# Slot-wise row one-hots on VectorE, later row numbers, a bank of their own for the centred weights, and two chunks of x rows by indirect transfers

**Profiler page.** One profiled execution on the slowest core, in us unless ns is written; L12 is line 12 of the kernel. 1 busy time (PEld: TensorE's weight loads), 2 busy tenths in 40 slices (PEclk: granted clock), 3 DMA queues, 4 the chain that ended last, 5 costly groups with the idle time before them and its releaser, 6 DMA issues.

```text
span 59.7 us, 1537 instructions
## 1 busy us (share of the span) xinstructions
PE 42.9 (72%) x563; PEld 36.9 (62%) x563; DVE 40.0 (67%) x155; ACT 27.2 (46%) x63; POOL 13.0 (22%) x26
## 2 busy tenths in 40 slices
PE   0001298899799999999999979969979899920000
PEld 0000275777589979659898848959769699910000
DVE  3967979699996008370329936966698549999620
ACT  0720667956991896402484327791760083000100
POOL 1930000762777677400000040000000000000000
PEclk9999999999999999999999999999999999999555
DMA  0574994011122113210000000000000430000033
GB/s 0 150 170 94 357 337 82 5 44 44 38 55 49 44 44 66 44 33 0 0 0 0 0 11 5 0 0 0 0 11 0 98 78 0 11 0 11 0 93 89
DMA packets 4617, 3.08 MB, mean 52 GB/s; under 512 B 2016, under 2 KB 3808, under 8 KB 4608
## 3 DMA queue, kind: packets, MB, share of 16 engines
q1 hardware_dynamic: 3488, 2.30, 13.4%
q0 software_dynamic: 320, 0.66, 4.6%
q10 hardware_dynamic: 800, 0.00, 0.7%
HBM read 2.43 MB, written 0.26 MB: 45 GB/s over the span
## 4 chain that ended last, share of the span: by engine, by line
DVE 43%; PE 27%; DMA 10%; ACT 6%; issue 6%; SPq 1%; DVEq 1%; ACTq 0%
DMA x_parts<-in_x 10%; DVE colhot L1010 9%; PE bank L611 6%; PE bank L632 5%; PE bank L762 3%; ACT h_parts L467 2%; DVE st L1142 2%; DVE x1n L1248 2%; DVE held L994 2%; PE bank L811 2%; DVE vals L1227 2%; DVE zmax L1215 2%; DVE zmax_f L1212 2%; DVE rowhot L999 2%; PE bank L652 1%
## 5 line engine op out<-in xcount | busy, mean ns | idle before, releaser
L347 POOL DMA_INDIRECT edge<-in_L_gnn_edge_table,eidx x10 | 10.0, 1002 | 11.0 <-DVE eidx L1018 8.5
L611 PE MATMUL bank<-x_parts,colhot 128*128 128x128 bf16 x120 | 8.2, 219 | 0.0
L611 PEld LDWEIGHTS bank<-x_parts,colhot 128*128 128x128 f16 x120 | 7.5, 98 | 0.3
L811 PE MATMUL bank<-h_parts,colhot 128*128 128x128 bf16 x120 | 7.6, 218 | 0.0
L811 PEld LDWEIGHTS bank<-h_parts,colhot 128*128 128x128 f16 x120 | 7.1, 96 | 0.2
L1010 DVE TENSOR_TENSOR colhot<-bank,slot_mid 128x512 f16<-128x512 f32 x8 | 5.3, 680 | 0.0
L577 PE MATMUL bank<-rowhot,posm 128*128 128x128 f16 (+1 forms) x48 | 4.1, 227 | 0.5 <-DVE colhot L1010 0.4
L536 PE MATMUL bank<-prefix,upper 128*128 128x2 f16 x1 | 0.2, 163 | 5.8 <-DVE prefix L1031 5.8
L374 ACT ACTIVATE adj<-adj_i 128x512 f16<-128x512 int32 x4 | 2.5, 637 | 3.2 <-DMA adj_i<-in_adj 3.2
L459 ACT ACT_TABLE_LOAD x3 | 3.8, 1283 | 0.1
L400 ACT COPY xr<-bank 128x512 f32<-128x512 f32 (+1 forms) x6 | 3.3, 546 | 1.2 <-PE bank L620 1.2
(11 more groups left out here) (181 smaller groups left out, 104.8 us busy)
## 6 DMA issues: line engine op xcount, KB each, us to landing
adj_i<-in_adj SPq DMA_DIRECT2D x4, 256.0 KB, 5.7
x_parts<-in_x SPq DMA_DIRECT2D x1, 256.0 KB, 6.1
x1n<-x SPq DMA_DIRECT2D x4, 64.0 KB, 2.1
out<-out_sb SPq DMA_DIRECT2D x2, 128.0 KB, 2.1
whh_sb<-in_L_gnn_w_hh SPq DMA_DIRECT2D x1, 192.0 KB, 6.6
wih_sb<-in_L_gnn_w_ih SPq DMA_DIRECT2D x1, 192.0 KB, 6.1
edge<-in_L_gnn_edge_table,eidx POOLq DMA_INDIRECT x10, 2.8
wcat<-in_L_gnn_W SPq DMA_DIRECT2D x1, 64.0 KB, 6.3
```

The lines of the kernel that those rows point to most:

```text
L347: nc.gpsimd.indirect_dma_start(out=edge[:, c], out_offset=None, in_=edge_table, in_offset=bass.IndirectOffsetOnAxis(ap=eidx[:, c:c + 1], a ...
L611: nc.tensor.matmul(x_bank[k % 2][:, i * P:(i + 1) * P], cols_at(jb, c), x3[:, s, jb], start=(jb == 0 and s == 0), stop=(jb == Q - 1 and s ...
L811: mm = nc.tensor.matmul(hg_at(c), cols_at(jb, c), h3[:, s, jb], start=(g == 0 and s == 0 and c % 4 == 0 and jb == 0), stop=False, skip_gro ...
```

**Starting point.**

| what | value |
|---|---|
| time, median of 3 runs | 62.68 us (62.23 to 62.79) |
| profiled execution: its time, its span | 61.39 us, 59.7 us |
| busy: PE, DVE, ACT, POOL | 42.9, 40.0, 27.2, 13.0 us |
| chain that ended last: DVE, PE, DMA | 43%, 27%, 10% |
| granted TensorE clock, mean | 0.96 |
| 12 matmuls of one `source_rows` in the chain | 0.69 to 0.71 us |
| DMA: packets, bytes, mean rate | 4617, 3.08 MB, 52 GB/s |

**Reference program.**

```python
# N = 512 nodes, H = 128 features, 4 heads of 32; adj is a sparse 0/1 matrix, T the edge table (512*512 rows of 128)
def gnn0(x, adj, T, w_ih, w_hh, b_ih, b_hh):
    agg = einsum('ij,jh,ijh->ih', adj, x, T.reshape(n, n, h))
    gi = agg @ w_ih.T + b_ih;  gh = x @ w_hh.T + b_hh
    r = sigmoid(ir + hr);  z = sigmoid(iz + hz);  nn = tanh(in_ + r * hn)
    return (1 - z) * nn + z * x
def gnn1(x, adj, W, a):                     # graph attention, 4 heads
    h = einsum('ni,hid->hnd', x, W)
    energy = leaky_relu(s_src[:, :, None] + s_dst[:, None, :], 0.2)
    att = softmax(where(adj > 0, energy, -9e15), axis=-1)
    return einsum('hij,hjd->hid', att, h).reshape(N, 128)
x = layernorm(x + gnn0(x, ...))
x = layernorm(x + gnn1(x, ...))
```

**Change tried.** Row one-hots with slots on the partitions (`rT`) are made on VectorE by comparing a row of numbers (`row_id`) with the row number of each slot (`slot_row`); the index matmuls have two further columns, which give this row number and the column number of each slot. The twelve `target_rows` matmuls are gone. The x rows of chunks 7 and 9 come by indirect transfers of GpSimd instead of `source_rows`. The four row-number matmuls (`rrow`), the copy on ScalarE and the two operations on `newrow` stand behind the second gates. The products have an order of their own (`SUMS`), `aggregate(1)` stands before `raw_x1(0)`, and the mean of the weights goes to bank 3 behind `hidden(1)`.

```diff
--- before.py
+++ after.py
...
 IDX = ((0,), (1,), (2, 3), (8,), (4, 5), (6, 7), (9,))
-XGROUP = ((0, 1), (2, 3), (8,), (4, 5), (6, 7), (9,))
+XGROUP = ((0, 1), (2, 3), (8,), (4, 5), (6,))
+XDMA = (7, 9)
+SUMS = (0, 1, 2, 3, 8, 7, 9, 4, 5, 6)
 PAIRW = 2 * CAP + 64
...
         slot0 = sb("slot0", [P, CAP], F16)
-        jcol = sb("jcol", [P, Q], F16)
-        icol = sb("icol", [P, 1], BF16)
+        jcol = sb("jcol", [P, Q, 3], F16)
+        icol = sb("icol", [P, 2, 3], BF16)
+        row_id = sb("row_id", [P, 2 * P])
         VS = 3 * P
...
         edge = sb("edge", [P, NC, H])
-        xr = sb("xr", [P, len(XGROUP), 4, P])
+        xg = sb("xg", [P, NC, P])
+        rT = sb("rT", [P, NC + 2, P])
+        slot_row = sb("slot_row", [P, NC])
+        xidx = sb("xidx", [P, len(XDMA)], U32)
         eprod = sb("eprod", [P, NC, H])
...
 
-        def xg_at(c):
-            k = group_of(c)
-            return xr[:, k, XGROUP[k].index(c)]
-
         def rT_at(c, t):
-            k = group_of(c)
-            return xr[:, k, 2 + XGROUP[k].index(c) if c < 8 else 1 + t % 2]
+
+            return rT[:, c if c < 8 else 8 + 2 * (c - 8) + t % 2]
 
...
                                allow_small_or_imprecise_dtypes=True).then_inc(s_slotc, 1)
-            nc.gpsimd.iota(jcol[:], [[1, Q]], base=0, channel_multiplier=Q,
+            pool.wait_ge(s_rw0, 3)
+            for k in (0, 2):
+                nc.gpsimd.iota(jcol[:, :, k], [[1, Q]], base=0, channel_multiplier=Q,
+                               allow_small_or_imprecise_dtypes=True).then_inc(s_cidx, 1)
+            nc.gpsimd.iota(icol[:, :, 0], [[0, 2]], base=0, channel_multiplier=Q * N,
                            allow_small_or_imprecise_dtypes=True).then_inc(s_cidx, 1)
-            nc.gpsimd.iota(icol[:], [[0, 1]], base=0, channel_multiplier=Q * N,
+            nc.gpsimd.iota(icol[:, :, 1], [[P, 2]], base=1, channel_multiplier=1,
                            allow_small_or_imprecise_dtypes=True).then_inc(s_cidx, 1)
...
                            channel_multiplier=1, allow_small_or_imprecise_dtypes=True).then_inc(s_rw, 1)
+            nc.gpsimd.iota(row_id[:], [[1, 2 * P]], base=1, channel_multiplier=0,
+                           allow_small_or_imprecise_dtypes=True).then_inc(s_rowid, 1)
             pool.wait_ge(s_cmask, 1)
...
                         in_offset=bass.IndirectOffsetOnAxis(ap=eidx[:, c:c + 1], axis=0)).then_inc(s_edge[c], 16)
+            for k, c in enumerate(XDMA):
+                pool.wait_ge(s_xidx, k + 1)
+                nc.gpsimd.indirect_dma_start(
+                    out=xg[:, c], out_offset=None, in_=x,
+                    in_offset=bass.IndirectOffsetOnAxis(ap=xidx[:, k:k + 1], axis=0)).then_inc(s_xd[k], 16)
             pool.wait_ge(s_flag, 1)
...
                 act.wait_ge(s_xg, k + 1)
-                n = 4 * P if len(XGROUP[k]) == 2 else 3 * P
-                nc.scalar.copy(xr[:, k].rearrange("p f h -> p (f h)")[:, 0:n], x_bank[k % 2][:, 0:n]).then_inc(s_xgc, 1)
+                cs = XGROUP[k]
+                nc.scalar.copy(xg[:, cs[0]:cs[-1] + 1].rearrange("p c h -> p (c h)"), x_bank[k % 2][:, 0:len(cs) * P])\
+                    .then_inc(s_xgc, 1)
 
...
             keep_xr(0)
-            act.wait_ge(s_rrp, 1)
-            nc.scalar.copy(rrow[:, 1:VS + 1], bank[7][0:16, 0:VS]).then_inc(s_rr, 1)
             act.wait_ge(s_ihp, 1)
...
             act.wait_ge(s_wap, 1)
-            nc.scalar.copy(wa, bank[1][:, 0:2 * NH]).then_inc(s_wa, 1)
+            nc.scalar.copy(wa, bank[3][:, 0:2 * NH]).then_inc(s_wa, 1)
             keep_xr(1)
...
 
-            def gates(g):
+            def gates(g, k=None, rows=None):
                 ts = slice(2 * g, 2 * g + 2)
...
                 nc.scalar.activation(g_z[:, ts], z_ps[:, ts], ACT.Tanh, bias=bias_rz[:, 1:2], scale=0.5).then_inc(s_tz, 1)
+                if k is not None:
+                    keep_xr(k)
+                if rows is not None:
+                    rows()
                 act.wait_ge(s_npre, g + 1)
...
 
+                def keep_rows():
+                    act.wait_ge(s_rrp, 1)
+                    nc.scalar.copy(rrow[:, 1:VS + 1], bank[7][0:16, 0:VS]).then_inc(s_rr, 1)
+
                 keep_xr(2)
                 keep_agg(0)
-                gates(0)
-                keep_xr(3)
+                gates(0, 3)
                 keep_xr(4)
-                keep_xr(5)
                 act.wait_ge(s_emp, 1)
...
                 scaled_h(0, h_parts[:, 0], s_h)
-                gates(1)
+                gates(1, rows=keep_rows)
                 ready(ACT.Sqrt, 2)
...
                 for c in IDX[e]:
+                    at = idx_bank[:, 3 * c:3 * c + 3]
                     for jb in range(Q):
-                        nc.tensor.matmul(idx_bank[:, c:c + 1], cols_at(jb, c), jcol[:, jb:jb + 1],
-                                         start=(jb == 0), stop=False)
+                        nc.tensor.matmul(at, cols_at(jb, c), jcol[:, jb], start=(jb == 0), stop=False)
                     if c < 8:
-                        mm = nc.tensor.matmul(idx_bank[:, c:c + 1], rows_at(c), icol[:], start=False, stop=True)
+                        mm = nc.tensor.matmul(at, rows_at(c), icol[:, 0], start=False, stop=True)
                     else:
-                        nc.tensor.matmul(idx_bank[:, c:c + 1], tail_rows(2 * (c - 8)), icol[:], start=False, stop=False)
-                        mm = nc.tensor.matmul(idx_bank[:, c:c + 1], tail_rows(2 * (c - 8) + 1), icol[:],
-                                              start=False, stop=True)
+                        nc.tensor.matmul(at, tail_rows(2 * (c - 8)), icol[:, 0], start=False, stop=False)
+                        mm = nc.tensor.matmul(at, tail_rows(2 * (c - 8) + 1), icol[:, 1], start=False, stop=True)
                 mm.then_inc(s_idxp, 1)
...
                     for s in range(3):
-                        nc.tensor.matmul(x_bank[k % 2][:, i * P:(i + 1) * P], cols_at(jb, c), x3[:, s, jb],
-                                         start=(jb == 0 and s == 0), stop=(jb == Q - 1 and s == 2))
-
-            def target_rows(k):
-
-                cs = XGROUP[k]
-                for i in range(2):
-                    at = (len(cs) + i) * P
-                    src = rows_at(cs[i]) if len(cs) == 2 else tail_rows(2 * (cs[0] - 8) + i)
-                    mm = nc.tensor.matmul(x_bank[k % 2][:, at:at + P], src, ident16[:], start=True, stop=True)
-                mm.then_inc(s_xg, 1)
-
-            def source_features(k):
-                for c in XGROUP[k]:
-                    source_rows(c)
-                target_rows(k)
+                        mm = nc.tensor.matmul(x_bank[k % 2][:, i * P:(i + 1) * P], cols_at(jb, c), x3[:, s, jb],
+                                              start=(jb == 0 and s == 0), stop=(jb == Q - 1 and s == 2))
+                if c == XGROUP[k][-1]:
+                    mm.then_inc(s_xg, 1)
 
...
                 pe.wait_ge(s_yT, g + 1)
+                pe.wait_ge(s_wcc, 1)
                 if g == 1:
...
             source_rows(1)
-            target_rows(0)
             source_rows(2)
-            pe.wait_ge(s_idx, len(IDX))
-            pe.wait_ge(s_rw, 1)
-            for t in range(Q):
-                first = 64 * (1 - t % 2)
-                mm = nc.tensor.matmul(bank[7][0:16, first:first + CAP], row_w[:, 16 * t:16 * t + 16], rows_of(t),
-                                      start=(t == 0), stop=(t == Q - 1), skip_group_check=True)
-            mm.then_inc(s_rrp, 1)
+            source_rows(3)
             pe.wait_ge(s_wih, 32)
...
                              start=True, stop=True).then_inc(s_totp, 1)
-            source_rows(3)
-            target_rows(1)
+            source_rows(8)
+            hidden(0, bank[0], range(Q))
             pe.wait_ge(s_ihT, 1)
             pe.wait_ge(s_abd, 1)
-            nc.tensor.matmul(bank[1][:, 0:2 * NH], wT[:, 3], a_bd[:].rearrange("p k n -> p (k n)"),
+            pe.wait_ge(s_col, NC)
+            nc.tensor.matmul(bank[3][:, 0:2 * NH], wT[:, 3], a_bd[:].rearrange("p k n -> p (k n)"),
                              start=True, stop=True).then_inc(s_wap, 1)
-            source_features(2)
+            hidden(1, bank[1], range(Q))
             pe.wait_ge(s_wa, 1)
             pe.wait_ge(s_ones, 3)
-            nc.tensor.matmul(bank[1][:, 0:H + 2 * NH], part128[:], wcat[:], start=True, stop=True).then_inc(s_cmp, 1)
-            hidden(0, bank[0], range(Q))
-            pe.wait_ge(s_wcc, 1)
-            hidden(1, bank[1], range(Q))
+            nc.tensor.matmul(bank[3][:, 0:H + 2 * NH], part128[:], wcat[:], start=True, stop=True).then_inc(s_cmp, 1)
             pe.wait_ge(s_flag, 1)
...
                     first = True
-                    for c in ORDER[5 * g:5 * g + 5]:
-                        pe.wait_ge(s_ep, ORDER.index(c) + 1)
+                    for c in SUMS[5 * g:5 * g + 5]:
+                        pe.wait_ge(s_ep, SUMS.index(c) + 1)
```

(83 more changed lines are left out.)

**Forecast.** PE was taken to bound the kernel from 19.5 to 27.6 us. aggregate(0) ending 0.4 us later, with 0.15 us back in the first gates, gave +0.25 us, 62.9 us; range 62.0 to 63.8.

**Outcome.** New time over old: 1.0192, so slower.

The changed kernel takes 62.86 us (median of 10 runs, 62.33 to 64.10) where the kernel before takes 61.94 us in runs beside it (10 runs, 61.26 to 62.79). The ratio is 1.0192, with a 95% interval of 1.0138 to 1.0247: slower by about 1.2 us. Some executions of every kernel here take over 1.5% longer than its shortest one, and the ratios are of the others alone, so they are not the quotients of the medians. The profiled execution took 63.1 us with a span of 61.4 us; a second profile of the same kernel, taken with the experiments, took 62.52 us with a span of 60.7 us.

The account below looks back on a forecast made before the run.

Parts of the forecast that it names:

- the likeliest case: Whole kernel: time within 1% of before, chance 0.45, against 0.23 for faster and 0.32 for slower; sum +0.25 us.
- The rival: Follow-up with the early mean: added VectorE and GpSimd work or later row numbers cost the time; within 0.2 us of the change.
- TensorE reaches the aggregation 1.0 us earlier: Ahead of aggregate(0): without target_rows and row-number matmuls, TensorE is through hidden(1) and the mean near 25.2 instead of 26.2 us.
- The products start 0.7 us later: VectorE's products ahead of aggregate(0): mean at 25.2 us behind hidden(1), so they begin near 26.3 instead of 25.59 us.
- The first aggregation ends 0.4 us later: aggregate(0): five products at 0.22 us and the last matmul end it near 28.0 us, 0.4 later than before.
- The one-hots on VectorE are free: Ahead of the totals: the new one-hots fall where VectorE sat idle 2.9 us, so they were given no price.
- The first gates give 0.15 us back: First gates: a shorter 1.05 us wait for copied x rows, against an added copy and four products, gives 0.15 us back.
- The other side: Slower case: indirect transfers queue on GpSimd; chunk 7 x rows landing 1 us after the first tanh hold gated(0); 63.9 us.
- With products free to start as early as before the change: Products ahead of aggregate(0): were they free to start at 25.6 us, the time would be about 62.2 us.
- The end of the span does not change: Last store, end of kernel: the prediction has no term for it and gives it no size.

**Why the prediction was right in its range and too low in its sum.**

The time of 62.86 us lies in the range given (62.0 to 63.8), but the likeliest case was a rise of 0.25 us, within 1%, and the change costs 1.9%, about 1.2 us. That 62.86 comes so close to the forecast sum of 62.9 us is luck: the sum added its 0.25 us to a time before of 62.68 us from three runs, and ten runs beside the change put that kernel at 61.94 us. Counted from 62.68 us the range ended at a rise of 1.1 us. The direction and the wait behind it were right; two terms were too small, the delay of the first aggregation (0.4 us forecast, 0.78 measured) and the end of the span (taken as unchanged, 0.6 to 0.7 us longer).

The lines below mark the stretches: `totals`, the copy on VectorE that opens the making of the flag on which all engines branch; the first matmuls of the first aggregation (the sum of five chunks of products); ScalarE's copy of that aggregation; and `out_sb`, VectorE's four last operations, whose results are stored. The kernel before, then the changed kernel:

```profile
22.40 0.17 DVE L1072 COPY totals<-bank 128x8 f32<-128x8 f32 x1 [2.91 <-PE bank L732]
...
26.03 1.13 PE L762 MATMUL bank<-xr,eprod 128*128 128x128 f32 x8
...
27.63 0.37 ACT L479 COPY aggT<-bank 128x256 f32<-128x256 f32 x1 [2.84 <-PE bank L766]
...
55.96 1.12 DVE L1152 TENSOR_SCALAR out_sb<-y,mv,rstd 128x128 f32<-128x128 f32 x4
```

```profile
23.02 0.17 DVE L1095 COPY totals<-bank 128x8 f32<-128x8 f32 x1 [0.32 <-PE bank L731]
...
27.43 1.13 PE L760 MATMUL bank<-rT,eprod 128*128 128x128 f32 x8 [1.51 <-DVE eprod L1189]
...
29.03 0.37 ACT L495 COPY aggT<-bank 128x256 f32<-128x256 f32 x1 [3.09 <-PE bank L764]
...
57.10 1.11 DVE L1174 TENSOR_SCALAR out_sb<-y,mv,rstd 128x128 f32<-128x128 f32 x4
```

From start to start, read from the profiles in us (for the change, from its two profiles):

| kernel | totals to the copy of the first aggregation | from there to first out_sb | first out_sb to end of span | time against before |
|---|---|---|---|---|
| before | 5.23 | 28.33 | 3.7 | 1 |
| the change | 6.01, 6.02 | 28.07, 28.10 | 4.3, 4.4 | 1.019 |
| the change, mean ahead of hidden(1) | 5.21 | 28.09 | 4.2 | 1.011 |
| the change, subtraction behind the branch | 4.67 | 28.08 | 3.6 | 0.980 |
| before, only the mean moved behind hidden(1) | 6.95 | 28.35 | 3.6 | 1.031 |
| the change, one instruction more in the branch not taken | 6.01 | 28.09 | 3.6 | 1.007 |
| before, 15 instructions more there | 5.23 | 28.33 | 3.6 | no ratio |

**Main cause: the mean of the weights was moved behind hidden(1), and VectorE, working in order, does nothing for the products until it has subtracted that mean.** The first aggregation ends 0.78 us later (6.01 instead of 5.23). Moving only the mean in the kernel before lengthened this stretch by 1.72 us and made the kernel 3.1% slower, with none of the other parts of the change. Putting the mean ahead of hidden(1) in the changed kernel took the 0.8 us back in this stretch; its time, 1.1% over the kernel before (0.3 to 1.9%), is not clear of the change's 1.9%, so this run shows it by the stretch and not by the time. Moving VectorE's subtraction behind the branch made the changed kernel 2% faster than the kernel before; of the 2.4 us that it gained on the change, 1.35 us lies in this stretch and 0.8 us at the end of the span, which is the second cause. The rival, that the added one-hots, transfers and row numbers cost the time, falls: with them all in place the first stretch was 5.21 us once the mean was early, and the stretch with the later row numbers is shorter than before.

**Second cause, not foreseen: the last store lands later.** The end of the span went from 3.7 us to 4.3 and 4.4. One more instruction in VectorE's branch that is never taken brought it to 3.6 us, and the kernel from 1.9% to 0.7% over the kernel before (0.9998 to 1.0146, on another chip). No executed work differs, so the lateness does not come from the work that the change does. What the eight profiles point to is the place of VectorE's code: the end is long in the three whose code for VectorE is that of the change (twice the change, once the form with the early mean, which reorders TensorE alone), and short in the five where it is not. One packet of an instruction queue (0.01 MB) runs near the end of every profile. In the three it comes 2.2 to 2.4 us after the first out_sb operation, amid the last store's data, and in the five 1.0 to 1.2 us after it, ahead of that data. The `DRAIN` of VectorE's sequencer behind out_sb takes 0.94 us in the three and 0.55 to 0.58 us in the five; those of TensorE and ScalarE are alike in all. The change, then the change with one instruction more (ns, and the start in us):

```profile
L41 DVEq DRAIN  x1: 936/936/936, 57.3 to 57.3; - x1
```

```profile
L41 DVEq DRAIN  x1: 579/579/579, 57.1 to 57.1; - x1
```

That the packet itself holds up the store is argued from this, and not shown; which place of the code brings it there is open, since 15 instructions added to the kernel before did nothing.

Point by point:

- *TensorE reaches the aggregation 1.0 us earlier, and this turns into a wait for VectorE.* Near: its work ahead of the aggregation was done 2.9 us after totals instead of 3.8, and it then stood idle 1.51 us for the first product.
- *The products start 0.7 us later.* Near: 0.83 us (4.02 us after totals instead of 3.19).
- *The first aggregation ends 0.4 us later.* Mis-sized: 0.78. The prediction put 1.7 us from the start of the first product to the end of the aggregation, five products and the last matmul, as if the products had some 0.3 us in hand against TensorE. They had not: TensorE's matmuls start 0.4 us after the first product and take 1.6 us, before and after, so it is 2.04 us before and 2.00 us after, and nearly the whole delay goes through.
- *The one-hots on VectorE are free.* Right: 2.27 us, in a wait of 2.9 us, of which 0.3 us is left.
- *The first gates give 0.15 us back, and the moved row numbers fill waits of their own size.* Right in kind: from the first aggregation to the first output it is 0.25 us shorter in every form of the change (28.07 to 28.10 against 28.33 to 28.35), of which 0.09 us lies ahead of `yT`, the result of the first half's gates (4.72 instead of 4.81 us).
- *The other side, the x rows of chunk 7 come so late that they hold the gates.* It did not happen: their product waited 0.21 us in the first profile (0.36 in the second) and was done 2.07 us before the gates. Its price, 63.9 us, lay above the range. Where the products started earliest they waited 2.00 us, and still 0.61 us were left.
- *With products free to start as early as before the change, about 62.2 us, 0.5 us below the time before.* Not borne out: with the mean ahead of hidden(1) they started 3.22 us after totals (3.19 before the change), the first aggregation came when it did before (5.21 against 5.23), and the kernel stayed 1.1% above the kernel before.
- *The end of the span does not change.* This was not written down but taken for granted, and it is the step that failed most: the end is 0.6 to 0.7 us longer.

The sum is then 0.78 less 0.25 plus 0.6 to 0.7, or 1.1 to 1.2 us, and about 1.2 us was measured.

**What to carry to other kernels.**

Before an operation is moved to a later place on one engine, look at what stands behind its reader on the reader's engine: here one subtraction of 0.3 us, ahead of a branch that all later work of VectorE passes, passed on its whole wait. Put such a reader behind the work that doesn't need it; with that the changed kernel came out 2% below the kernel before, though 0.8 us of what it gained on the change came from the end of the span. And compare the first and the last microseconds of two profiles too, since a shift in them can come from where code lies; an instruction added to a branch never taken can tell it apart.

**What the runs showed of the hardware that was not expected.**

- From the start of the last operation ahead of the branch to the first operation behind it VectorE took 1.08 to 1.09 us in the kernel before, in the change and with the mean moved, 0.3 us of it the operation itself.
- The last store landed at most 2.1 us after its issue where no instruction packet ran amid its data, and 2.7 to 2.9 us where one did (three profiles of the change and of the change with an early mean). The Trainium skill says on its page "Runtime: NRT & Kernel Launch", under "Instruction fetch mechanics", that "Branching breaks sequential prefetch" and that a jump outside the window that is held forces a fetch by DMA. In the trace one packet runs near the end of every profile, 1.0 to 1.2 us after the first out_sb operation or, in those three, 2.2 to 2.4 us after it; no run here shows that a branch brings it.
- The four matmuls of the ranks of tile 1 took 0.71 us in one profile of the change and 1.27 us in the other, at a granted clock that the rows give as 1.00 in both; the time ahead of totals was 0.9 us longer in the second case. First the profile where they were fast, then the one where they were slow:

```profile
11.48 0.71 PE L573 MATMUL bank<-step,adj_turn 128*128 128x512 f16 x4
```

```profile
11.46 1.27 PE L573 MATMUL bank<-step,adj_turn 128*128 128x512 f16 x4
```

  The Trainium skill, on "TensorE: Matmul & The Clock Gate" (Part 1), says that the number of slow matmuls at the start varies from run to run of one kernel, and these two rows agree in that the same four matmuls are slow in one execution and fast in the other; with a granted clock of 1.00 in both they do not show why. Times inside a span are therefore counted here from `totals`, behind these matmuls.
